# An attention block with both its products in half-precision parts, one chain of inverse norms, and a first batch prepared by head pairs

**Profiler page.** One profiled execution on the slowest core, in us unless ns is written; L12 is line 12 of the kernel. 1 busy time (PEld: TensorE's weight loads), 2 busy tenths in 40 slices (PEclk: granted clock), 3 DMA queues, 4 the chain that ended last, 5 costly groups with the idle time before them and its releaser, 6 DMA issues.

```text
span 690.2 us, 15619 instructions
## 1 busy us (share of the span) xinstructions
PE 628.1 (91%) x6586; PEld 441.7 (64%) x6586; DVE 525.4 (76%) x958; ACT 514.6 (75%) x578; POOL 261.1 (38%) x327
## 2 busy tenths in 40 slices
PE   4856899999999999999999999999999998999894
PEld 1223466667767677667766677667766676768684
DVE  3483569787798787887798787887788788683876
ACT  1625788988788878889788878888788876777641
POOL 1002343133461554334461554344461355140523
PEclk9987999999999999999999999999999999999997
DMA  4000001000000100001000100001000100010001
GB/s 141 0 0 16 0 4 29 1 2 2 16 1 2 31 16 2 2 2 32 16 1 3 31 1 2 2 1 31 2 1 2 31 2 1 2 31 2 2 2 46
DMA packets 14449, 8.94 MB, mean 13 GB/s; under 512 B 674, under 2 KB 14123, under 8 KB 14379
## 3 DMA queue, kind: packets, MB, share of 16 engines
q1 hardware_dynamic: 14378, 7.94, 4.1%
HBM read 5.84 MB, written 2.10 MB: 12 GB/s over the span
## 4 chain that ended last, share of the span: by engine, by line
PE 61%; ACT 21%; DVE 9%; issue 4%; POOL 3%; DMA 1%; SPq 0%; POOLq 0%; ACTq 0%; DVEq 0%
PE score L331 16%; PE bank L304 12%; PE acc L363 9%; ACT prob L652 7%; ACT prob L645 6%; PE acc L356 6%; PE acc L358 5%; PE bank L315 5%; PE bank L383 4%; ACT sq L632 4%; DVE p_lo L969 3%; POOL prob L804 2%; PE bank L372 2%; ACT kT L601 2%; DVE p_hi L967 2%
## 5 line engine op out<-in xcount | busy, mean ns | idle before, releaser
L804 POOL TENSOR_SCALAR_AFFINE_SELECT prob<-prob 128x256 f32<-128x256 f32 (+1 forms) x192 | 107.5, 589 | 354.0 <-ACT prob L652 354.0
L645 ACT ACTIVATE prob<-score 128x768 f32<-128x768 f32 (+1 forms) x192 | 161.8, 885 | 42.6 <-PE score L331 40.0
L331 PE MATMUL score<-qT,kT 64*128 64x512 f32 (+3 forms) x1024 | 166.8, 453 | 3.6 <-issue 2.2
L652 ACT ACTIVATE prob<-prob,exp_bias 128x2560 f32<-128x2560 f32 x64 | 155.6, 2431 | 0.0
L304 PE MATMUL bank<-w_c,xT 128*128 128x512 f32 x256 | 131.6, 646 | 15.1 <-ACT vf L591 6.6
L356 PE MATMUL acc<-vs,p_hi 128*128 128x65 f16 x896 | 129.0, 193 | 8.7 <-DVE og L980 4.8
L363 PE MATMUL acc<-vs,prob 128*128 128x65 f32 x768 | 134.8, 285 | 0.0
L969 DVE TENSOR_TENSOR p_lo<-prob,p_hi 128x1792 f16<-128x1792 f32 x64 | 131.6, 2056 | 2.2
L358 PE MATMUL acc<-vs,p_hi 128*128 128x64 f16 x896 | 128.8, 194 | 0.0
L358 PE MATMUL acc<-vs,p_lo 128*128 128x64 f16 x896 | 128.5, 194 | 0.0
L356 PE MATMUL acc<-vs,p_lo 128*128 128x65 f16 x896 | 128.2, 193 | 0.0
(11 more groups left out here) (133 smaller groups left out, 788.6 us busy)
## 6 DMA issues: line engine op xcount, KB each, us to landing
xin<-in_L_attn_tokens_dram SPq DMA_DIRECT2D x8, 256.0 KB, 2.9
xres<-in_L_attn_tokens_dram SPq DMA_DIRECT2D x8, 256.0 KB, 3.1
out_dram<-res SPq DMA_DIRECT2D x7, 256.0 KB, 2.4
prob<-in_L_attn_Wkv_dram SPq DMA_DIRECT2D x1, 512.0 KB, 4.6
prob<-in_L_attn_Wq_dram SPq DMA_DIRECT2D x1, 512.0 KB, 5.6
w_out<-in_L_attn_Wout_dram SPq DMA_DIRECT2D x1, 256.0 KB
out_dram<-res SPq DMA_DIRECT2D x2, 128.0 KB, 1.8
late<-dft_dram SPq DMA_DIRECT2D x1, 192.0 KB
```

The costliest lines, as they stand in the source:

```text
L331: mm = pe.matmul(s[:, h, at:at + N - j * P], kT[i % 2][rows, j * P:(j + 1) * P], qT[i % 2][rows, g, j * P:N], start=True, stop=True)
L645: act.activation(prob[q % 3][:, at:at + 2 * w].rearrange("p (g n) -> p g n", g=2), score[(UNITS * k + u) % 2][:, :, 0:w], ACT.Tanh).then_i ...
L652: act.activation(prob[q % 3][:], prob[q % 3][:], ACT.Exp, bias=exp_bias[:, 0:1], scale=SOFTCLAMP * DH ** -0.5).then_inc(exp_done, 1)
L804: gp.affine_select(out=blk, in_=blk, compare_op=ALU.is_ge, fill=0.0, base=0, pattern=[[0, 2], [0, 2], [1, P]] if n == 1 else [[0, 2], [1, P]],
```

**Timings so far.**

- time, median of 3 runs (lowest to highest): 685.63 us (685.44 to 691.08)
- the profiled execution: its own time, its span: 691.88 us, 690.2 us
- busy over the span: TensorE, VectorE, ScalarE, GpSimd: 628.1, 525.4, 514.6, 261.1 us
- 336 to 414 us (78.00 us): TensorE, VectorE, ScalarE, GpSimd busy: 75.82, 64.59, 64.66, 35.01 us
- granted TensorE clock from 336 to 414 us; from 30 to 60 us: 1.00; 0.79
- 0 to 60 us: TensorE, VectorE, ScalarE busy: 36.05, 29.23, 23.56 us

**Computes.**

```python
# x: 8 batches of 512 tokens, 128 features; QH = 16 query heads over H = 8 key heads, DH = 64
def attn(tokens):
    x = rmsnorm(tokens, norm_w)
    q = (x @ Wq) per query head; k, v = halves of (x @ Wkv) per key head
    q = l2norm(q) * (q_gamma + 1) * sqrt(DH);  k = l2norm(k) * (k_gamma + 1) * sqrt(DH)
    sim = tanh(q @ k.T / 50) * 50 * DH ** -0.5      # causal
    return (softmax(sim) @ v) over all heads @ Wout
x = x + layernorm(attn(layernorm(x)))
x = x + layernorm(real(ifft(fft(x) @ w_freq)) + bias)
```

**Modification.** All blocks of the values product use half-precision parts, so `halves` splits all 2560 columns, and GpSimd splits all four tiles of values. The inverse norms of a batch's four tiles (two for batch 1) come from one chain. The mean is subtracted from the tokens in place of being taken out of the weights. Batch 0 is projected, squared and normalised by head pairs for all four tiles at once, its values and the whole preparation of batch 1 move into batch 0's iteration, the loads of the weights are split in order of need, and some transposes that nothing reads stand at the start. The diff, cut:

```diff
-        vf = [sb(f"vf{i}", [P, KH, DH]) for i in range(HALF_J)]
-        vs16 = [sb(f"vs16_{i}", [P, HALF_J, KH, 2 * DH + 2], FP16) for i in range(2)]
-        vs32 = {t: [sb(f"vs32_{t}_{i}", [P, KH, DH + 1]) for i in range(3 if t == HALF_J else 2)]
-                for t in range(HALF_J, T)}
+        vf = [sb(f"vf{i}", [P, KH, DH]) for i in range(T)]
+        vs = [sb(f"vs{i}", [P, T, KH, 2 * DH + 2], FP16) for i in range(2)]
 
         prob = [sb(f"prob{i}", [P, P_LEN]) for i in range(3)]
-        p_hi = [sb(f"p_hi{i}", [P, P_HALF], FP16) for i in range(2)]
-        p_lo = [sb(f"p_lo{i}", [P, P_HALF], FP16) for i in range(2)]
+        p_hi = [sb(f"p_hi{i}", [P, P_LEN], FP16) for i in range(2)]
+        p_lo = [sb(f"p_lo{i}", [P, P_LEN], FP16) for i in range(2)]
...
+            def first_project(i):
+                for t in range(T):
+                    wait(pe, first_copied, 2 * i + t // 2 - 1)
+                    mm = pe.matmul(score[t // 2][:, t % 2, 0:PAIR_W], xT[:, t * P:(t + 1) * P],
+                                   w_c[:, i * PAIR_W:(i + 1) * PAIR_W], start=True, stop=True)
+                    if t % 2 == 1:
+                        mm.then_inc(first_written, 1)
+            def first_values(t):
+                wait(pe, w_scaled, 5)
+                wait(pe, *vacant(0, "v0", t))
+                pe.matmul(bank_of(0, "v0", t)[:], xT[:, t * P:(t + 1) * P], w_c[:, QK:], start=True, stop=True)\
+                  .then_inc(written(0, "v0", t)[0], 1)
+            def warm(n):
+                for _ in range(n):
+                    pe.transpose(score[1][:, 1, 0:P], ident[:], ident[:])
             def transposes(m, i, par, parts=range(3)):
...
                 wait(pe, lo_done, q + 1)
-                wait(pe, mask_done, 3 * (q + 1))
                 if q == 0:
                     pe.wait_ge(m_step, 3)
                 if k == 0:
-                    wait(pe, v16_done, 2 * HALF_J * (b + 1))
-                    for t in range(HALF_J, T):
-                        wait(pe, *copied(*tile_use(b, t, 3)))
+                    wait(pe, v_done, 2 * T * (b + 1))
                 for h in range(2):
                     head = 2 * (k // G) + h
                     for t in range(T):
                         o = acc[:, h, t * (DH + 1):(t + 1) * (DH + 1)]
                         for j in range(t + 1):
                             at = P_AT[j][h] + (t - j) * P
-                            if j < HALF_J:
-                                for part, pr in enumerate((p_hi, p_lo)):
-                                    pe.matmul(o, pr[k % 2][:, at:at + P], vs16[par][:, j, head, 0:DH + 1],
-                                              start=(j == 0 and part == 0), stop=False)
-                                    mm = pe.matmul(o[:, 0:DH], pr[k % 2][:, at:at + P],
-                                                   vs16[par][:, j, head, DH + 2:], start=False,
-                                                   stop=(j == t and part == 1))
-                            else:
-                                vs = vs32[j][b % len(vs32[j])]
-                                mm = pe.matmul(o, prob[q % 3][:, at:at + P], vs[:, head, :],
-                                               start=False, stop=(j == t))
+                            for part, pr in enumerate((p_hi, p_lo)):
+                                pe.matmul(o, pr[k % 2][:, at:at + P], vs[par][:, j, head, 0:DH + 1],
+                                          start=(j == 0 and part == 0), stop=False)
+                                mm = pe.matmul(o[:, 0:DH], pr[k % 2][:, at:at + P], vs[par][:, j, head, DH + 2:],
+                                               start=False, stop=(j == t and part == 1))
                 mm.then_inc(av_done, 1)
...
             pe.wait_ge(s_const, 6)
+            warm(WARM)
             token_transpose(0, 0)
+            warm(WARM // 2)
+            wait(pe, *copied(*token_use(0)))
+            pe.wait_ge(w_scaled, 2)
+            first_project(0)
+            pe.wait_ge(g_step, 2)
+            pe.transpose(acc[:, 1, 0:UN], g8, ident[0:UN, 0:UN]).then_inc(g_pe, 1)
             pe.wait_ge(max_step, 2)
             pe.transpose(acc[0:1, 0, 0:P], w_top[:], ident[:]).then_inc(max_pe, 1)
             pe.wait_ge(w_scaled, 4)
-            for c in range(4):
-                pe.matmul(score[c // 2][:, c % 2, :], center[:], w_nw[:, c * 512:(c + 1) * 512], start=True, stop=True)\
-                  .then_inc(w_centered, 1)
-            pe.wait_ge(g_step, 2)
-            pe.transpose(acc[:, 1, 0:UN], g8, ident[0:UN, 0:UN]).then_inc(g_pe, 1)
+            first_project(1)
             pe.wait_ge(max_step, 4)
             pe.matmul(acc[:, 0, P:P + 1], ones_row[:], w_guard[:], start=True, stop=True).then_inc(max_pe, 1)
-            pe.wait_ge(w_ready, 4)
-            for t in range(T):
-                project(0, t)
-            token_transpose(1, 1)
-            for t in range(2):
-                project(1, t)
+            first_project(2)
+            first_project(3)
             transposes(0, 0, 0)
...
+            def center_tokens(m, par):
+                for t in range(T):
+                    gp.tensor_scalar(xin[par][:, t, :], xin[par][:, t, :], ln[0][1][:, t, 0:1], None, ALU.subtract)\
+                      .then_inc(x_centered, 1)
+            def v_halves(m, t, par):
 
                 wait(gp, av_done, UN * (m - 1))
-                for t in range(HALF_J):
-                    wait(gp, *copied(*tile_use(m, t, 3)))
-                    gp.tensor_copy(vs16[par][:, t, :, 0:DH], vf[t][:]).then_inc(v16_done, 1)
-                    wait(gp, v16_done, 2 * HALF_J * m + 2 * t + 1)
-                    gp.tensor_tensor(vs16[par][:, t, :, DH + 2:], vf[t][:], vs16[par][:, t, :, 0:DH], ALU.subtract)\
-                      .then_inc(v16_done, 1)
+                wait(gp, *copied(*tile_use(m, t, 3)))
+                gp.tensor_copy(vs[par][:, t, :, 0:DH], vf[t][:]).then_inc(v_done, 1)
+                wait(gp, v_done, 2 * T * m + 2 * t + 1)
+                gp.tensor_tensor(vs[par][:, t, :, DH + 2:], vf[t][:], vs[par][:, t, :, 0:DH], ALU.subtract)\
+                  .then_inc(v_done, 1)
...
+            def center_first():
+                wait(ve, mv_done[0], T)
+                for t in range(T):
+                    ve.tensor_scalar(xin[0][:, t, :], xin[0][:, t, :], ln[0][1][:, t, 0:1], None, ALU.subtract)\
+                      .then_inc(x_centered, 1)
...
-            def inverse_norms(m, half, par):
-                chain, step = 2 * m + half, 0
+            def inverse_norms(m, part, par):
+                tiles = slice(2 * part, 2 * part + 2) if m == 1 else slice(0, T)
+                heads = slice(0, HEADS) if m else (slice(0, PAIR_HEADS), slice(PAIR_HEADS, HEADS))[part]
+                nt, nh = tiles.stop - tiles.start, heads.stop - heads.start
+                g, h, y, x, bi = (buf[:, 0:nt * nh].rearrange("p (t h) -> p t h", t=nt)
+                                  for buf in (ssg, ssh, ysq, yxx, bits))
+                r = rn[:, tiles, heads]
+                chain, step = (2 * m + part if m < 2 else m + 2), 0
 
                 def then(ins):
                     nonlocal step
@@ -937,20 +1047,30 @@
                     ins.then_inc(rn_chain, 1)
                     wait(ve, rn_chain, RN_STEPS * chain + step)
 
-                wait(ve, ssq_done, T * m + 2 * half + 2)
+                wait(ve, ssq_done, (1, T)[part] if m == 0 else T * m + tiles.stop)
                 wait(ve, token_done, 2 * m + 1)
-                for n in range(2):
-                    t = 2 * half + n
-                    then(ve.tensor_scalar(ssg[:, n * HEADS:(n + 1) * HEADS], ssq[:, t], floor[par][:, t:t + 1], None,
-                                          ALU.max))
-                then(ve.tensor_scalar(ssh[:], ssg[:], -0.5, None, ALU.mult))
-                then(ve.tensor_scalar(bits[:], ssg[:].bitcast(INT32), 1, None, ALU.logical_shift_right))
-                r = rn[:, 2 * half:2 * half + 2].rearrange("p t h -> p (t h)")
-                then(ve.tensor_scalar(r.bitcast(INT32), bits[:], -1.0, float(0x5F3759DF), ALU.mult, ALU.add))
+                then(ve.tensor_tensor(g, ssq[:, tiles, heads], floor[par][:, tiles].rearrange("p (t o) -> p t o", o=1)
+                                      .broadcast_to([P, nt, nh]), ALU.max))
+                then(ve.tensor_scalar(h, g, -0.5, None, ALU.mult))
+                then(ve.tensor_scalar(bi, g.bitcast(INT32), 1, None, ALU.logical_shift_right))
+                then(ve.tensor_scalar(r.bitcast(INT32), bi, -1.0, float(0x5F3759DF), ALU.mult, ALU.add))
                 for k in range(3):
-                    then(ve.tensor_tensor(ysq[:], r, r, ALU.mult))
-                    then(ve.tensor_tensor(yxx[:], ysq[:], ssh[:], ALU.mult))
-                    then(ve.scalar_tensor_tensor(out=r, in0=yxx[:], scalar=1.5, in1=r, op0=ALU.add, op1=ALU.mult))
+                    then(ve.tensor_tensor(y, r, r, ALU.mult))
```

(195 more changed lines are left out.)

105 lines of the change are left out of this document (62 added, 43 removed).

**Outcome.** Run time went up by 3.8%.

The kernel after takes 714.04 us (median of 4 runs, 712.56 to 717.9) against 688.0 us before (685.44 to 691.08) in the same comparison: a ratio of 1.0385, 95% interval 1.0315 to 1.0456, so 3.9% slower. The executions of before lie near 685.4 or near 690.7 us, and the traced one (691.88 us) is of the upper group, so a difference from its trace comes out some 6 us larger than one of medians. The profiled execution of after took 715.07 us with a span of 713.3 us.

What follows compares the result with a forecast made beforehand. The prediction took TensorE to bound the steady state, at 75.8 busy of 78.0 us. From 685.6 us it took 24 us for seven shorter batches and 28 us for the earlier start, giving 634 us, range 614 to 656.

Steps and rivals of the forecast that it cites:

- 24 us from seven shorter batches: Steady batches: 74.5 us in place of 78, 3.5 us a batch, about 24 us over seven batches.
- The first step of the sum: Steady state: TensorE, busy 75.8 of 78.0 us, sets the pace; half-precision blocks save it 5.6 to 6 us a batch.
- The second step: Steady batch: VectorE's longer splits leave it and TensorE needing about 72 us each, fitting imperfectly side by side in 74.5 us.
- scaling with the columns: VectorE's two parts: 1792 to 2560 columns takes 1240 and 2056 ns to at most 1771 and 2937 ns.
- The third step: Kernel start: first scores near 24 us, 40 us sooner, some 12 us pushed into batch 0, 28 us net.
- The rival that the prediction named: Steady batches: longer probability chain, VectorE with GpSimd's doubled value splitting sets 85 us a batch, about 700 us; chance 0.03.

**Why the prediction was wrong.**

The prediction was 634 us, faster: 28 us from the start and 24 us from seven shorter batches. Measured were 714 us, 3.9% slower. **The main cause is the price of the half-precision parts outside TensorE, on VectorE and GpSimd, and the step that failed is that this work would fit beside TensorE's.** With VectorE's splits kept at 1792 columns and GpSimd's value split nearly removed, which leaves part of the work out, the kernel with the new product took 661.9 us; with both in full it took 714.0 us. Those 52 us ate 13.5 us from the new start and 10 us from TensorE's shorter product. By the medians, in us:

| what is changed, on top of the line above | time | difference |
|---|---|---|
| kernel before | 685.6 | |
| new start, order and single chain; product as before | 672.1 | -13.5 |
| all blocks in half-precision parts, at hardly any splitting cost for values and none more for probabilities | 661.9 | -10.2 |
| GpSimd's and VectorE's splits in full | 714.0 | +52.1 |

Of the 52 us, GpSimd's splits alone gave 10.7 (672.6 us with VectorE's splits short) and VectorE's longer splits alone 35.9 (697.8 us with GpSimd's nearly removed); the last 5.5 appear only with both.

The first step of the sum, "TensorE sets the pace", was half wrong. It rested on 75.8 busy of 78.0 us. The product did fall by the predicted 0.72 us a unit, 5.8 us a batch, but with hardly anything else added the batch fell only from 77.22 to 75.21 us. A batch has eight units of attention, each with one exp on ScalarE. Three of the eight intervals between exps took 1.8 us of the saving; in another, TensorE's saved 0.7 us became a 0.76 us wait for ScalarE's copy out of a PSUM bank. Over the batch TensorE's waits rose from 1.9 to 5.3 us, those for ScalarE from 1.6 to 4.1 us: ScalarE's copies and exps stood close behind TensorE. The trace of before had a hint: in the same 78 us the weight loads (the second busy time) filled only 54.27 us.

```profile
336.00:414.00 78.00, 75.82 (x829) 54.27 (x830) 64.59 (x119) 64.66 (x74) 35.01 (x38) 1.00 0.03 8
```

The Trainium skill says in "Perfetto Trace Analysis", section "Identifying the Most-Contended Engine", that for TensorE the busy share of matmuls is not a good measure of how close it is to roofline, and that the share of peak arithmetic (MFU) and the busy share of the weight loads are to be used. This case agrees in direction: the batch gave up 2.0 us for 5.8 us of TensorE's work, with matmuls busy 75.82 and weight loads 54.27 of 78.00 us.

The second step, which cost most, was the overlap with VectorE. The sum had 10 to 11 us of longer splits, less 3 us for the chain, fitting into a batch of 74.5 us because VectorE and TensorE would each need about 72. The totals came out, the batch did not: in batch 3 of after TensorE was busy 71.26 us and VectorE 72.63, and the batch took 81.58.

```profile
300.87:382.45 81.58, 71.26 (x915) 49.23 (x912) 72.63 (x103) 64.05 (x73) 41.51 (x46) 0.98 0.04 11
```

VectorE's total came out partly by luck: scaling with the columns gave 4.71 us for the two parts, which take 4.32 us undisturbed, and GpSimd's work beside them brought the mean to 4.69. A total is not a schedule. The splits stand in a row between one unit's exp and its values product, and where two come close, with statistics and a norm between them, VectorE worked 13.5 us without a gap and TensorE waited 2.98 us for its end; the interval between the exps of units 5 and 6 went from 7.64 to 11.23 us. Moving two of VectorE's pieces there behind the split shortened that interval to 8.23 us and made the kernel slower still, 731.8 us, since the work then stood ahead of the next unit's split. Other orders were not tried. Two things came on top that the prediction had no term for. GpSimd's value splits slow the probability splits that they overlap, from 1.49 to 1.88 us and from 2.83 to 3.63 us, in three units of eight. And after the wait of 2.98 us TensorE's granted clock was 0.61 over 4.0 us, at the lower of its levels (0.50, 1.2 of 2.4 GHz) for three of them, and the next product took 3.93 us and not 2.6. With GpSimd's splits nearly gone that wait was 1.78 us, the product ran at 2.63 us and the interval fell to 8.56 us.

On the contention with GpSimd, the Trainium skill says in "SBUF — State Buffer", section "SBUF: two separate sides", that VectorE operations with two SBUF inputs or in a 2-port mode share a port pair with GpSimd and that one holds off the other. The trace agrees, in both ways. VectorE's two parts grew by 0.40 and 0.80 us, at 1792 columns as at 2560, which is about two thirds of the 0.62 and 1.12 us that GpSimd's cast and subtraction take alone. GpSimd's two grew to 2.13 and 2.24 us beside them, and its mask of 1.63 us took 5.79 us beside VectorE's subtraction and norm multiplications. VectorE's cast has one SBUF input; that it runs in a 2-port mode is not shown here.

The third step was the start: 40 us sooner, 12 us pushed into batch 0, 28 us net. The 12 us were sized too small. The first scores came 43.1 us sooner (21.50 against 64.61 us) and the first exp 46.3 us, but batch 0 became 26.8 us longer even with the old product (100.16 against 73.33 us), and 33.9 us longer in the kernel after. Batch 0 now waits for work that had stood ahead of it. Two rows of after: its window, and TensorE's transposes for batch 1, waiting for the last norm multiplication, which VectorE's program has at the end of batch 0.

```profile
28.85:136.04 107.19, 79.69 (x815) 48.85 (x815) 80.31 (x105) 72.54 (x85) 45.35 (x45) 0.92 0.03 8
```

```profile
117.14 2.91 PE L347 MATMUL bank<-ident,qk 128*128 128x128 f32 x12 [9.06 <-DVE qk L1078]
```

TensorE is busy 79.69 of 107.19 us there. By the medians the new start gave 13.5 us, half of what was forecast; by the two traced executions (691.88 and 671.36 us) it gave 20.5 us. Which piece of batch 0 costs most was not tried.

The rival that the prediction named, VectorE's and GpSimd's longer chain as the new pace at 85 us a batch and 700 us in all, comes nearest to what happened: the batch became 81.6 us, and the smaller gain of the start made the time 714 us. VectorE was not full, though (72.63 of 81.58 us); it set the pace where its work stood in a row. The rival had been given a chance of 0.03.

**What to carry to other kernels.**

An engine that is busy 97% by its matmuls is not shown to set the pace: look at what each interval of the batch waits for, and at the weight loads, before its saving is put into the sum at full value. When work goes from one engine to another, price it where it stands, between a producer and the consumer that waits, and not by the receiving engine's total over the batch. Count what a third engine does at the same time on the same memory side, and what a wait does to TensorE's clock.

**What the runs showed of the hardware.**

GpSimd's split of a value tile cost VectorE beside it a fixed amount: a 2560-column cast went from 1.49 to 1.88 us and a two-input subtraction from 2.83 to 3.63 us, and with 1792 columns they went from 1.09 to 1.48 and from 2.02 to 2.83 us. So about 0.4 and 0.8 us were added at both lengths. In the other direction GpSimd's cast and subtraction of 512 columns went from 0.61 and 1.12 us alone to as much as 3.2 and 2.25 us in the steady batches, and its three masks from 1.36 to 5.79 us. A GpSimd record beside VectorE's work thus holds its waiting too. A half-precision block of four matmuls took about 0.12 us and an fp32 one 0.25 us, as the trace of before had shown, and a values product of 80 half-precision matmuls took 2.6 us at a granted clock of 1.00 (2.4 GHz) and 4.53 us at 0.50 (1.2 GHz).
